# Conv attention, linear attention and a two-of-eight expert layer on one core: the routing chain by repeated maxima with scratch in PSUM, TensorE kept busy between, and the first products with x moving

**Profiler page.** The page is one execution under the profiler, slowest core; times in us unless marked ns, Lnnn a source line. Parts: engine busy times, 40 slices in busy tenths (PEclk is TensorE's granted clock), DMA queues, the critical chain, the costliest instruction groups (busy, mean ns, idle before and its releaser), DMA issues.

```text
span 433.0 us, 7249 instructions
## 1 busy us (share of the span) xinstructions
PE 375.2 (87%) x2177; PEld 312.3 (72%) x2177; DVE 259.6 (60%) x581; ACT 148.9 (34%) x321; POOL 179.9 (42%) x185
## 2 busy tenths in 40 slices
PE   8989989799999999950165999999999999999725
PEld 4755344587867667740064999999999999999713
DVE  0044255779623258778965676766767676766445
ACT  1035360224423312210002645445454545444214
POOL 1156002519960058888705335353444444331200
PEclk9555598789999999965555999999999999999955
DMA  6954000000440034665004664545565555755076
GB/s 156 244 144 122 7 1 2 0 2 1 129 128 2 0 97 111 178 186 135 0 0 135 141 155 138 151 134 141 141 142 147 139 152 134 137 135 108 29 238 208
DMA packets 37822, 47.09 MB, mean 109 GB/s; under 512 B 7409, under 2 KB 32842, under 8 KB 37786
## 3 DMA queue, kind: packets, MB, share of 16 engines
q1 hardware_dynamic: 34042, 37.68, 32.9%
q0 software_dynamic: 3744, 8.95, 7.9%
HBM read 39.11 MB, written 7.50 MB: 108 GB/s over the span
## 4 chain that ended last, share of the span: by engine, by line
PE 43%; DVE 8%; DMA 3%; issue 1%; POOL 0%; ACT 0%; SPq 0%; ACTq 0%; DVEq 0%; POOLq 0%
PE bank L1388 10%; PE bank L1376 6%; PE bank L1389 5%; PE bank L1362 3%; PE bank L1364 3%; PE bank L1363 3%; PE bank L1365 3%; PE bank L1366 3%; PE bank L1343 2%; DVE t_tok L1103 2%; PE bank L1333 2%; DMA y_back<-y_rows 1%; DMA y_rows<-y_sb,to_row 1%; PE bank L1390 1%; DMA z_in<-z_rows,from_row 1%
## 5 line engine op out<-in xcount | busy, mean ns | idle before, releaser
L700 POOL DMA_INDIRECT y_rows<-y_sb,to_row x39 | 38.4, 986 | 91.9 <-DVE y_sb L1083 89.8
L1388 PE MATMUL bank<-w_all,h_hi 128*128 x234 | 71.9, 370 | 0.7 <-DVE y_sb L1083 0.7
L1075 DVE TENSOR_TENSOR h_lo<-bank,h_hi 128x384 fp32r<-128x384 f32 x78 | 39.9, 553 | 36.7 <-ACT h_hi L805 36.7
L797 ACT ACTIVATE h_f<-h_f 128x384 f32<-128x384 f32 x78 | 41.0, 526 | 58.0 <-DVE h_f L1067 58.0
L1389 PE MATMUL bank<-w_all,h_lo 128*128 x234 | 58.4, 249 | 0.0
L1067 DVE TENSOR_TENSOR h_f<-bank,b_in 128x384 f32<-128x384 f32 x78 | 43.4, 557 | 15.9 <-PE bank L1366 14.2
L691 POOL DMA_INDIRECT z_in<-z_rows,from_row x39 | 37.9, 973 | 30.1 <-DVE from_row L1032 14.2
L1388 PEld LDWEIGHTS bank<-w_all,h_hi 128*128 128x128 f32 x234 | 44.0, 188 | 1.1 <-issue 1.1
L1389 PEld LDWEIGHTS bank<-w_all,h_lo 128*128 128x128 f32 x234 | 44.7, 191 | 0.0
L790 ACT CAST zs_hi<-bank 128x256 fp32r<-128x256 f32 x39 | 14.5, 372 | 62.2 <-PE bank L1343 62.0
L674 POOL TENSOR_SCALAR var_eps<-mean_var 128x2 f32<-128x2 f32 x16 | 3.9, 247 | 76.0 <-DVE mean_var L890 76.0
(11 more groups left out here) (200 smaller groups left out, 836.3 us busy)
## 6 DMA issues: line engine op xcount, KB each, us to landing
b_in<-in_b_dram SPq DMA_DIRECT2D x78, 192.0 KB, 3.5
w_raw<-in_w_dram SPq DMA_DIRECT2D x8, 576.0 KB, 4.2
w_raw<-in_w_dram SPq DMA_DIRECT2D x8, 384.0 KB, 3.5
w_raw<-in_w_dram SPq DMA_DIRECT2D x16, 192.0 KB, 4.1
y_back<-y_rows SPq DMA_DIRECT2D x8, 384.0 KB, 6.1
t_tok<-in_x_tok_dram SPq DMA_DIRECT2D x1, 1536.0 KB, 8.4
z_rows<-z_tok SPq DMA_DIRECT2D x8, 192.0 KB, 2.6
xa<-in_x_rows_dram SPq DMA_DIRECT2D x4, 256.0 KB, 4.6
```

The lines of the kernel that those rows point to most:

```text
L700: nc.gpsimd.indirect_dma_start(out=y_rows, out_offset=bass.IndirectOffsetOnAxis(ap=to_row[:, j:j + 1], axis=0), in_=y_sb[:, j % Y_RING], i ...
L797: nc.scalar.activation(h, h, ACT.Gelu).then_inc(gelu_done, 1)
L1075: nc.vector.tensor_tensor(h_lo[:, j % 2, three], bank[5 + half][:, 0:HALF].rearrange("p (k t) -> p k t", k=3), h_hi[:, j % 2, three].bitca ...
L1388: mm(dst, h_hi[:, j % 2, f], both, start=(f == 0), stop=False)
```

**Timings so far.**

| what | before |
|---|---|
| time, median of 3 | 432.85 us |
| profiled execution: its own time, its span | 434.79 us, 433.0 us |
| mean granted TensorE clock | 0.851 |
| busy: PE, PEld, DVE, ACT, POOL | 87%, 72%, 60%, 34%, 42% |
| first products (first product to the end of the last copy) | 7.38 to 26.01 us |
| scores stage, 26 to 54 us, granted clock | 0.50 |
| first link of the routing chain (L972) | 196.14 us |
| chosen written (L987) | 207.41 to 207.87 us |
| by_rank (L991) | 208.19 us, 1.75 us |
| L997, the first link that reads the count (128 elements from a bank) | 209.98 us, 0.29 us |
| token_hot (L1018) begins | 215.28 us |
| row_hot (L1025), four | 218.22 us, 4.62 us |
| list products (L1333), 32 | 219.49 us, 7.03 us |
| from_row (L1032) | 226.78 us |
| granted clock, 260 to 390 us | 1.00 |

**Task.**

```python
# x: (8, 192, 16, 16)
q, k, v = x by Wq, Wk, Wv            # 1x1 convolutions to 24 channels
logits = einsum('bchw,blw->bchl', q, k.reshape(b, ck * h, w))
x = gamma * (softmax(logits) @ v.reshape(b, ck * h, w)) by Wc + x
t = tokens(x)                        # (8, 256, 192)
t = t + linear_attention(layernorm(t))   # exp features, 12 heads of 16, M = 32
z = layernorm(t).reshape(2048, 192)
gates = softmax(z @ gate_w + gate_b)     # 8 experts
topk_gates, topk_idx = top_k(gates, 2)
topk_gates = topk_gates / (sum(topk_gates) + 1e-09)
for e in range(8):
    out = out + combine[:, e:e+1] * (gelu(z @ w1[e] + b1[e]) @ w2[e] + b2[e])
t = t + out
```

**Patch.**

- First products: x is loaded as two parts of 96 channels. It is the moving operand of two products per quarter, with the 72 columns of the weights as the stationary one; the result (72 x 512) is copied to SBUF by ScalarE and turned by four transposes (`qkvT`). The identity is loaded after the first quarter of x.
- The products of `qf`, `y` and `proj` that ran over 64 rows or gave 64 rows run over 128; the added rows are zeros set by GpSimd.
- Routing: the comparison of every gate with every other is replaced by two rounds of maximum, equality and a descending number that breaks ties. Most intermediate tiles lie in PSUM banks. Both counts come from 32 products, and the weights of the two experts are the two maxima.
- TensorE runs products of the identity with itself, whose result nobody reads, between the links of the chain.

```diff
-    out = [("qkv", q) for q in range(HH // 4)] + [("vT", 0)] + cuts(0)
+    out = [("qkv", 0), ("qkv", 1), ("qkvT", 0), ("qkv", 2), ("qkvT", 1), ("qkv", 3), ("qkvT", 2), ("qkvT", 3), ("vT", 0)]
+    out += cuts(0)
...
+        def scratch(n, at, *shape):
+            flat = bank[n][:, at:at + math.prod(shape)]
+            names = "abc"[:len(shape)]
+            if len(shape) == 1:
+                return flat
+            return flat.rearrange(f"p ({' '.join(names)}) -> p {' '.join(names)}", **{x: k for x, k in zip(names, shape)})
+
+        lg = scratch(6, 0, TT, E)
+        gates = scratch(6, TT * E, TT, E)
+        key = scratch(6, 2 * TT * E, TT, E)
+        left = scratch(6, 3 * TT * E, TT, E)
+        by_place = scratch(0, 0, TT, TOP, E)
+        place_of = scratch(0, 256, TT, TOP)
+        tile_of = scratch(0, 288, TT, TOP)
+        row_of = scratch(0, 320, TT, TOP)
+        n_tiles = scratch(0, 352, E)
+        first_tile = scratch(0, 360, E)
+        token_no = scratch(0, 368, TT)
+        tile_used = scratch(0, 384, E, 16)
+        earlier = scratch(1, 0, E, E)
+        tile_sum = scratch(1, 64, TT, TOP)
+        rounded = scratch(1, 96, TT, TOP)
...
-            sp.dma_start(w0a[:], w_qkv0[0:P]).then_inc(ld_w0, 16)
-            sp.dma_start(w0b[0:CB], w_qkv0[P:C]).then_inc(ld_w0, 16)
-            sp.dma_start(own_rows[:], batches).then_inc(ld_rows, 16)
+            sp.dma_start(w0a[0:CX], w_qkv0[0:CX]).then_inc(ld_w0, 16)
+            sp.dma_start(w0b[0:CX], w_qkv0[CX:C]).then_inc(ld_w0, 16)
             for q in range(HH // 4):
                 four, cols = slice(4 * q, 4 * q + 4), slice(4 * q * BATCH * WW, 4 * (q + 1) * BATCH * WW)
-                sp.dma_start(xa[:, four].rearrange("c h b -> c (h b)"), x_rows[0:P, cols]).then_inc(ld_x[q], 16)
-                sp.dma_start(xb[0:CB, four].rearrange("c h b -> c (h b)"), x_rows[P:C, cols]).then_inc(ld_x[q], 16)
-            sp.dma_start(ident[:], eye).then_inc(ld_const, 16)
+                sp.dma_start(xa[0:CX, four].rearrange("c h b -> c (h b)"), x_rows[0:CX, cols]).then_inc(ld_x[q], 16)
+                sp.dma_start(xb[0:CX, four].rearrange("c h b -> c (h b)"), x_rows[CX:C, cols]).then_inc(ld_x[q], 16)
+                if q == 0:
+                    sp.dma_start(ident[:], eye).then_inc(ld_eye, 16)
+                    sp.dma_start(own_rows[:], batches).then_inc(ld_rows, 16)
...
+            sp.wait_ge(pads_done, 5)
...
+            nc.gpsimd.memset(proj_bb[:], 0.0).then_inc(pads_done, 1)
+            nc.gpsimd.memset(kv_b[:], 0.0).then_inc(pads_done, 1)
+            nc.gpsimd.memset(feat_b[:], 0.0).then_inc(pads_done, 1)
...
                 if step == "qkv":
+                    ps = filled_bank(act, (step, i, 0))
+                    if i >= X3:
+                        act.wait_ge(filled, JOB["qkvT", i - X3, 0] + 1)
+                    nc.scalar.copy(x3[0:3 * CK, i % X3], ps[0:3 * CK]).then_inc(x3_done, 1)
+                elif step == "qkvT":
...
-                    nc.scalar.activation(qpb[0:CB, i % QQ], ps[0:CB], ACT.Exp).then_inc(qp_done, 1)
+                    nc.scalar.activation(qpb[:, i % QQ], ps[:], ACT.Exp).then_inc(qp_done, 1)
...
-            nc.scalar.activation(gates[:], logits[:], ACT.Exp).then_inc(gate_exp, 1)
+            nc.scalar.activation(gates, lg, ACT.Exp).then_inc(gate_exp, 1)
...
+            def over_slots(t, n):
+                return t.unsqueeze(3).broadcast_to([P, t.shape[1], TOP, n])
+
+            g_max, _, g_rec, top_sum = (gate_stat[:, k] for k in range(4))
+            g_sum = scratch(1, 128, TT)
+            nums = c_iota[:, 0:SLOTS]
             dve.wait_ge(logits_done, BATCH)
-            link(nc.vector.tensor_tensor(logits[:], logits[:], gate_b_sb[:].unsqueeze(1).broadcast_to([P, TT, E]), ALU.add))
-            link(nc.vector.tensor_reduce(g_max, logits[:], AX.X, ALU.max))
-            link(nc.vector.tensor_tensor(logits[:], logits[:], over_experts(g_max), ALU.subtract))
+            for k in range(RING):
+                dve.wait_ge(*drained(last_fill[k]))
+            link(nc.vector.tensor_tensor(lg, logits[:], gate_b_sb[:].unsqueeze(1).broadcast_to([P, TT, E]), ALU.add))
+            link(nc.vector.tensor_reduce(g_max, lg, AX.X, ALU.max))
+            link(nc.vector.tensor_tensor(lg, lg, over_experts(g_max), ALU.subtract))
             dve.wait_ge(gate_exp, 1)
-            link(nc.vector.tensor_reduce(g_sum, gates[:], AX.X, ALU.add))
+            link(nc.vector.tensor_reduce(g_sum, gates, AX.X, ALU.add))
             link(nc.vector.reciprocal(g_rec, g_sum))
-            link(nc.vector.tensor_tensor(gates[:], gates[:], over_experts(g_rec), ALU.mult))
-            other = gates[:].unsqueeze(2).broadcast_to([P, TT, E, E])
-            own = gates[:].unsqueeze(3).broadcast_to([P, TT, E, E])
-            nc.vector.tensor_tensor(beats[:], other, own, ALU.is_gt).then_inc(top, 1)
-            chain[0] += 1
-            link(nc.vector.tensor_tensor(ties[:], other, own, ALU.is_equal))
-            link(nc.vector.tensor_tensor(ties[:], ties[:], lower_sb[:].unsqueeze(1).broadcast_to([P, TT, E, E]), ALU.mult))
-            link(nc.vector.tensor_tensor(beats[:], beats[:], ties[:], ALU.add))
-            link(nc.vector.tensor_reduce(rank[:], beats[:], AX.X, ALU.add))
-            nc.vector.tensor_scalar(chosen[:], rank[:], 1.5, None, ALU.is_lt).then_inc(chosen_done, 1)
-            dve.wait_ge(chosen_done, 1)
-            with nc.allow_low_precision(reason="whole numbers up to 16"):
-                nc.vector.tensor_reduce(chosen_sum[:], chosen[:].rearrange("p t e -> p e t"), AX.X, ALU.add).then_inc(chosen_done, 1)
-            link(nc.vector.tensor_tensor(by_rank[:], rank[:].unsqueeze(2).broadcast_to([P, TT, TOP, E]),
-                                         c_rank.unsqueeze(1).unsqueeze(3).broadcast_to([P, TT, TOP, E]), ALU.is_equal))
-
+            link(nc.vector.tensor_tensor(gates, gates, over_experts(g_rec), ALU.mult))
+            down = c_down.unsqueeze(1).broadcast_to([P, TT, E])
+            for k in range(TOP):
+                rest = left if k else gates
+                link(nc.vector.tensor_reduce(weight_of[:, :, k], rest, AX.X, ALU.max))
+                link(nc.vector.tensor_tensor(key, rest, over_experts(weight_of[:, :, k]), ALU.is_equal))
+                link(nc.vector.tensor_tensor(key, key, down, ALU.mult))
+                link(nc.vector.tensor_reduce(g_max, key, AX.X, ALU.max))
+                link(nc.vector.tensor_tensor(left if k else by_rank[:, :, 0], key, over_experts(g_max), ALU.is_equal))
+                if k == 0:
+                    link(nc.vector.scalar_tensor_tensor(out=left, in0=by_rank[:, :, 0], scalar=-2.0, in1=gates,
+                                                        op0=ALU.mult, op1=ALU.add))
+            nc.vector.tensor_tensor(chosen[:], by_rank[:, :, 0], left, ALU.add).then_inc(chosen_done, 1)
+            seen["chosen"] = chain[0]
+            link(nc.vector.tensor_copy(by_rank[:, :, 1], left))
+            link(nc.vector.tensor_copy(token_no, c_token))
 
             dve.wait_ge(counted, 1)
-            fills = compare[:, 0:16].rearrange("p a b -> p (a b)").rearrange("p (e m) -> p e m", e=E)
-            link(nc.vector.tensor_tensor(fills, bank[1][:, 0:E].unsqueeze(2).broadcast_to([P, E, 16]),
+            link(nc.vector.tensor_tensor(tile_used, bank[3][:, 0:E].unsqueeze(2).broadcast_to([P, E, 16]),
                                          c_fill.unsqueeze(1).broadcast_to([P, E, 16]), ALU.is_gt))
-            link(nc.vector.tensor_reduce(n_tiles[:], fills, AX.X, ALU.add))
-            earlier = compare[:, 0:8]
-            link(nc.vector.tensor_tensor(earlier, lower_sb[:], n_tiles[:].unsqueeze(1).broadcast_to([P, E, E]), ALU.mult))
-            link(nc.vector.tensor_reduce(first_tile[:], earlier, AX.X, ALU.add))
-            dve.wait_ge(counted, 2)
-            link(nc.vector.scalar_tensor_tensor(out=place_in[:], in0=first_tile[:].unsqueeze(1).broadcast_to([P, TT, E]),
-                                                scalar=float(P), in1=bank[2][:, 0:TT * E].rearrange("p (t e) -> p t e", t=TT),
-                                                op0=ALU.mult, op1=ALU.add))
-            link(nc.vector.tensor_tensor(by_place[:], by_rank[:], place_in[:].unsqueeze(2).broadcast_to([P, TT, TOP, E]),
+            link(nc.vector.tensor_reduce(n_tiles, tile_used, AX.X, ALU.add))
+            link(nc.vector.tensor_tensor(earlier, lower_sb[:], n_tiles.unsqueeze(1).broadcast_to([P, E, E]), ALU.mult))
+            link(nc.vector.tensor_reduce(first_tile, earlier, AX.X, ALU.add))
+            before = bank[RING][:, 0:TT * E].rearrange("p (t e) -> p t e", e=E)
+            link(nc.vector.tensor_tensor(by_place, by_rank[:], before.unsqueeze(2).broadcast_to([P, TT, TOP, E]), ALU.mult))
+            link(nc.vector.tensor_reduce(place_of, by_place, AX.X, ALU.add))
+            link(nc.vector.tensor_scalar(rounded, place_of, 0.5 - P / 2, 1.0 / P, ALU.add, ALU.mult))
```

(119 more changed lines are left out.)

7 lines of the change are left out of this document (1 added, 6 removed).

**Estimate beforehand.** The prediction took TensorE as the bound in the first products and VectorE in the routing chain. It summed 432.9 - 7 (first products) - 11 (routing chain and what follows) = 415 us, range 405 to 423.

**After the run.** Change in run time: -4.1%.

The changed kernel takes 416.5 us (median of 4, 414.62 to 417.94) against 433.01 us before in the same comparison: ratio 0.9594, 95% interval 0.9509 to 0.968.

The account below looks back on a forecast made before the run.

Parts of the forecast that it names:

- 11 from the routing chain and what follows it: Routing chain, token lists and first expert tiles: shorter VectorE links and a clock kept up save 11 us together.
- Padding adds no columns to a product: Padded products: no added columns, and the memsets fall into time in which GpSimd idled; no time was priced.
- First products, forecast 7 us: Start of the kernel: with x moving, between 1 and 10 us less depending on the granted clock; 7 us taken.
- Up to 3 us more in the scores stage: Scores stage behind the first products, which ran at 0.50 of the clock: up to 3 us more gained.
- Routing, up to the chosen experts: First link to chosen experts, 11.7 us: some 20 links near 0.3 us save 5.9; keep-warm products make TensorE 2 us late.
- Count even, places 1.4 us less: Routing chain: count waits some 2 us for 32 products against 1.75 before, even; places 3.9 us in place of 5.3.
- Lists 2.7 us less, first tiles 3 us less: Token lists with TensorE kept busy: 2.7 us less than 7.0; first expert tiles with an earlier clock rise: about 3 less.

**Why the total was right and its terms were not.**

The measured outcome, 16.5 us less (433.0 to 416.5 us), has three main parts, and each is shown by undoing it alone. The padding of three kinds of products to 128 rows gives 7 us: with it undone the stretch between the first z_hi copy and the last logits returns from 111.9 to 118.9 us at the same mean granted clock of 0.92 and the kernel takes 423.6 us. The routing chain up to the row numbers (from_row) gives 7.1 us, and it is there only with the scratch in PSUM: with the scratch in SBUF the chain takes 32.0 us in place of 23.8 and the kernel 423.2 us (418.3 to 427.9). The old comparison with its scratch in PSUM was not run, so what the two rounds of maximum add to it stays open. The first products give 3.6 us at the first transposes of the scores in these two executions, and 3.6 to 5.9 us over all kernels that were run: with x as weights again, and its split and the order of the first loads as before, the kernel takes 421.6 us. The forecast was 415 us: 7 us from the first products, 11 from the routing chain and what follows it, none from the padding. That it came within 1.5 us of the measured time was luck.

- **"Padding adds no columns to a product", priced at nothing.** The step failed, and it is the largest miss. The columns were indeed the same. But where products over 64 rows stood between products over 128 rows the starts lay further apart: up to 0.52 us from one `proj` product to the next before, 0.33 after. The four `y` products up to the next transpose took 1.58 us before (148.20 to 149.78) and 0.86 after, the four of `proj` 1.98 and 1.30. That is 1.40 us in this pair of steps; an estimate for eight such pairs is 11.2 us. 7.0 us of them arrived at the last logits: up to the last y_t copy the stretch is 8.6 us shorter, and behind it, where VectorE sets the pace, 1.6 us longer. The padding alone, put into the old kernel, shortens the same stretch by 6.6 us. The Trainium skill, page "TensorEngine Tiling (Array Packing)", section "Key Properties", says that changing the tiling mode drains TensorE. The pitches agree with a cost at each change from 128 to 64 rows and back, but no run here separates the change from a cost of the product over 64 rows itself.

- **First products, forecast 7 us.** Using x as the moving operand was to end them early if TensorE kept its higher clock. That step was right and came out better than forecast: with x moving, the clock stayed at 1.00 up to 16 us, where it had fallen to 0.50 at 10.4, and the last copy came 10.3 us earlier. The miss is the step from there to the end. VectorE's queue has the preparation of the feature weights between the last quarter and the first maximum of the scores, and feat_w lands only at 22.2 us, after a wait of 6.0 us; its first operation then took 2.72 us beside GpSimd in place of 0.28. Before, the load had landed while the slow first products still ran. With the two loads of feat_w moved ahead of t_tok the kernel takes 408.5 us and the first transposes come 7.8 us earlier, which shows where the rest of the 10 us had gone.

- **Up to 3 us more in the scores stage, should the clock stay up.** Nothing came: its clock was 0.50 from 17 to 50 us, as before, and the stretch to the first z_hi copy is 44.07 us in both.

- **Routing, up to the chosen experts, forecast 5.9 us less from shorter links and 2 us lost to the keep-warm products (products whose result nobody reads), 3.9 in all.** It took 7.4 us in place of 11.7, 4.3 less. Both terms were off and they cancel. The first link, which reads logits and bias from SBUF, took 1.48 us and not 0.3, and the links behind it came 0.33 us apart. TensorE was not late: its keep-warm products had finished and its count began 0.1 us after chosen was written; the clock was back at 1.00 from 191 us on. The forecast was right that VectorE was stretched beside GpSimd, and with the scratch in SBUF one operation shows it: 0.29 us while GpSimd stood, 1.46 us while it worked. The Trainium skill, page "SBUF — State Buffer", section "Who interferes with whom", says that an instruction of VectorE with two inputs in SBUF contends with one of GpSimd that reads SBUF, and that one with at most one such input, outside the two-port modes, does not. The trace agrees: with an operand in a bank no link took more than 0.43 us for 256 elements while GpSimd worked.

- **Count even, places 1.4 us less.** The count (from chosen to the first link that reads it) took 1.35 us in place of 2.11, with all 32 products done in 1.1 us at a clock of 1.00. The places took 4.2 us in place of 5.3, 1.1 less.

- **Lists 2.7 us less, first tiles 3 us less, both by a clock kept up.** Both terms were two to three times too large: 1.0 and 1.5 us came. The lists began at 1.00, but the clock was 0.50 again from 205 us; from row_hot to from_row it took 7.5 us in place of 8.6. The step that failed is that the keep-warm products keep TensorE busy and its clock up through the lists: they left TensorE idle for 2.2 of the 4.8 us from 198.0 to 202.8, and the clock then fell some 2 us into the list products, during which TensorE did not pause. Which of the two brought it down stays open. At the first tiles the clock was 1.00 as forecast, but the term was mis-sized: before the change TensorE worked only 4.6 of the 10 us from 227 to 237 us, and the operations of ScalarE and VectorE between its products took the same 0.37 and 0.42 us at either clock. Without any keep-warm product these two stretches are 1.0 and 1.4 us longer and the part before them 0.7 us shorter.

- **The end.** From the first y_sb on the changed kernel lost 2.5 us. 1.3 of them lie in the last load of y_rows back to SBUF, 6.60 us in place of 5.29. It is no chance of one execution: from the last y_sb to the last transposes every other kernel made from the changed one took 20.3 to 21.6 us too, where the old kernel took 18.8 and the old one with the padding alone 19.8. The cause was not tested and stays open.

In sum 7 + 11 + 0 was forecast, and 3.6 + 8.7 + 7.0 with 2.5 us lost at the end is what the two traces show. The sum stood within 1.5 us only because the missing term on one side and the terms that were too large and the loss at the end on the other nearly cancel.

**What to carry to other kernels.**

When a stage gets faster, look at what the engine behind it must pass before it can take the result up: a wait that the slow stage had hidden, here for a small load issued late, can take most of the gain. When small products alternate between 128 and 64 rows, read the pitch from start to start and not the columns; zeros in the unused rows can be cheaper. And before replacing an algorithm on VectorE, compare the same operation's duration with GpSimd working and standing: here two rounds over 128 numbers, with their operands in SBUF, took 14.9 us where the comparison of 1024 had taken 11.7, and 7.4 us with the operands in PSUM.

**What was not expected of the hardware.**

- A `proj` product of 192 columns over 64 rows and its neighbour over 128 rows start up to 0.52 us apart; with both over 128 rows 0.33 us. The added rows cost nothing that shows.
- The warm-up products of 384 columns took 0.69 us a record in a stretch whose granted clock reads 1.00. The first products after the change, 512 columns, took 0.43 us a record (start to start) a few microseconds later. The granted clock alone did not tell the pace in the first 6 us.
- The clock fell from 1.00 to 0.50 at about 205 us, some 2 us into the list products, during which TensorE did not pause; it had stood for 1.0 and 1.3 us in the 4 us ahead of them. These products load 128 columns of weights for 40 moving columns, and in the kernel before the clock fell 3 us into the first products, which loaded 128 columns for 72.
- In one and the same sequence of instructions, from the first scores transpose to the first z_hi copy, the moment at which the clock rose differed between the eight kernels, each profiled once, and the stretch took 40.3 to 45.1 us. That is about 1% of the kernel's time, and nothing in the instructions of that stretch accounts for it. The granted clock of a stretch has to be read beside its length before two kernels are compared.
